# Edge attributes handed over turned and summed into the score bank, with 14 equal edge blocks

**Trace summary.** How to read it: one execution, slowest core, us unless ns; L and a number is a source line. 1 busy time by engine, 2 the same in 40 slices (tenths; PEclk the granted TensorE clock), 3 DMA queues, 4 the chain that set the end, 5 groups by cost and what they waited for, 6 DMA issues and landing times. The chain is left out here.

```text
span 2077.1 us, 34701 instructions
## 1 busy us (share of the span) xinstructions
PE 1358.6 (65%) x10549; PEld 1216.9 (59%) x10549; DVE 1123.1 (54%) x3773; ACT 608.7 (29%) x1158; POOL 955.9 (46%) x1001
## 2 busy tenths in 40 slices
PE   1978463664654565465466353788289999989685
PEld 1944263654554464465365353677279989879564
DVE  4658566676676666667666575466322222222256
ACT  2346403303312312321321100122034434434341
POOL 0055537766766766766767750066512222222100
PEclk9999675775776776676677576888589999999887
DMA  7279625445534534544544420357722232242282
GB/s 250 90 248 377 181 73 148 126 117 140 148 104 139 152 103 132 152 112 127 152 106 116 106 75 0 109 160 260 200 74 66 70 96 71 84 156 71 69 263 89
DMA packets 171090, 275.76 MB, mean 133 GB/s; under 512 B 36064, under 2 KB 115948, under 8 KB 170796
## 3 DMA queue, kind: packets, MB, share of 16 engines
q0 software_dynamic: 47552, 130.73, 22.1%
q1 hardware_dynamic: 113290, 130.98, 20.6%
q10 hardware_dynamic: 10114, 12.39, 1.9%
HBM read 230.85 MB, written 43.96 MB: 132 GB/s over the span
## 5 line engine op out<-in xcount | busy, mean ns | idle before, releaser
L799 POOL DMA_INDIRECT rows<-xn_rows,srcT x784 | 753.2, 961 | 356.9 <-issue 241.5
L1167 PE MATMUL g_pA<-g_place,rows 128*128 128x128 f32 x3136 | 385.7, 290 | 55.2 <-DVE g_place L997 55.2
L1167 PEld LDWEIGHTS g_pA<-g_place,rows 128*128 128x128 f32 x3136 | 382.7, 206 | 59.0 <-DVE g_place L997 59.0
L1593 POOL DMA_INDIRECT results<-x_res,x_place x108 | 105.9, 980 | 341.7 <-DVE x_res L1656 336.3
L1578 ACT ACTIVATE x_hid<-x_pH,b_sb 128x128 f32<-128x128 f32 x432 | 158.5, 368 | 242.0 <-PE x_pH L1617 217.1
L997 DVE TENSOR_SCALAR g_place<-g_ramp,relT,g_alphaS 128x128 f32<-128x128 f32 x784 | 216.5, 356 | 12.1 <-DVE g_basew L982 9.6
L1617 PEld LDWEIGHTS x_pH<-x_xT,w_sb 128*128 128x128 f32 x1728 | 211.7, 194 | 15.1 <-issue 8.9
L1623 PE MATMUL x_pY<-w_sb,x_hid 128*128 128x256 f32 x864 | 214.4, 391 | 7.1 <-DVE x_res L1656 7.1
L1617 PE MATMUL x_pH<-x_xT,w_sb 128*128 128x128 f32 x1728 | 214.8, 278 | 3.9 <-issue 2.2
L1096 PE MATMUL g_pR<-score_bits,g_onehot 128*128 128x49 bf16 x2352 | 109.8, 213 | 135.5 <-ACT g_onehot L1042 135.2
L1096 PEld LDWEIGHTS g_pR<-score_bits,g_onehot 128*128 128x128 bf16 x2352 | 97.4, 116 | 158.8 <-ACT g_onehot L1042 157.1
(11 more groups left out here) (297 smaller groups left out, 1915.2 us busy)
## 6 DMA issues: line engine op xcount, KB each, us to landing
rows<-in_edge_attr SPq DMA_DIRECT2D x49, 512.0 KB, 8.4
g_low<-low_digits SPq DMA_DIRECT2D x98, 256.0 KB
x_rows<-rows_by_expert SPq DMA_DIRECT2D x109, 129.0 KB
rows<-xn_rows,srcT POOLq DMA_INDIRECT x784, 2.8
f_res<-results SPq DMA_DIRECT2D x13, 896.0 KB, 13.6
w_sb<-in_w ACTq DMA_DIRECT2D x18, 512.0 KB, 5.2
w_sb<-in_w SPq DMA_DIRECT2D x14, 512.0 KB, 11.4
xn_rows<-rows SPq DMA_DIRECT2D x7, 903.0 KB, 5.2
```

The costliest lines, as they stand in the source:

```text
L799: pool.indirect_dma_start(s.rows[:, t % RING, :], None, s.xn, bass.IndirectOffsetOnAxis(ap=s.srcT[:, t:t + 1], axis=0)).then_inc(ring[t % ...
L1167: last = pe.matmul(sums_of(n)[:, c, :], s.rows[:, (t + m) % RING, c * P:(c + 1) * P], place[:, n % 4 * WT_TILES + m, :], start=(m == 0 and ...
L1593: pool.indirect_dma_start(s.results, bass.IndirectOffsetOnAxis(ap=place[:, 0:1], axis=0), res[:, :], None).then_inc(res_out, 16)
```

**Starting point.**

- time, median of 3 runs: 2083.28 us (2081.37 to 2083.29)
- the profiled execution's own time: 2078.94 us
- its span in the trace: 2077.1 us
- TensorE matmul busy: 1358.6 us, 65%
- VectorE busy: 1123.1 us, 54%
- GpSimd busy: 955.9 us, 46%
- ScalarE busy: 608.7 us, 29%
- moved by DMA: 275.76 MB
- mean granted TensorE clock: 0.802 of full speed

**Reference program.**

```python
# N, E, D, ED = 6250, 100000, 256, 64; edges come sorted by dst
xn = layernorm(x)
z = xn @ W.T
logits = z[src] @ a_src + z[dst] @ a_dst + edge_attr @ a_e
e = leaky_relu(logits, 0.2)
alpha = segment_softmax(e, dst)                  # max, exp, sum by destination
gnn = segment_sum(alpha[:, None] * z[src], dst)
mix = per_head_normed_kv(xn) + xn                # 8 heads of 32, one K^T V over all nodes
x1 = x + gnn + mix
y = x1 + moe_top2_of_16(layernorm(x1))           # residual and norm around the experts
```

**Patch.** The host hands over the edge attributes also as a turned array (two tiles of 64 attributes on the 128 partitions), W turned, and the source and destination indices by columns. The stage that worked out all attribute products ahead of the loop is gone. Each block loads its turned attributes (28 pairs of tiles), and 28 matmuls with a sliding window over a padded weight column add them into the bank to which the source scores are then added by a matmul with the identity. `constants` and `node_rows` become one function, `front`, with ScalarE normalising, the copies shared between ScalarE and VectorE, and the node scores worked out by sliding weights as well, as lines, and turned back. There are 14 blocks of 56 tiles. ScalarE builds a block's seven lookup chunks after the exponentials of the block before, and issues their loads itself. Three head batches are done in block 0 and one in each of blocks 1 to 10, after the block's lookups. Zeroing `agg` moves from `constants` into block 0. For unsorted edges the rest stays in `sort_edges`.

```diff
-BLOCKS = [56] * 13 + [32, 16, 8]
+BLOCKS = [56] * 14
 ...
 # sync, per block
+            def load_attr(b, B):
+                if b:
+                    sp.wait_ge(attr_done, b)
+                sp.dma_start(attr[:, 0:B.R // 2, :], s.attr_turned[:, B.t0 // 2 * P:(B.t0 + B.R) // 2 * P].rearrange("p (m e) -> p m e", e=P)).then_inc(attr_in, 16)
 ...
+        PER = RM // TC
+        heads_of = [tuple(range(3))] + [(b + 2,) for b in range(1, len(batches) - 2)]
 # vector
             for b, B in enumerate(every):
-                if b < len(batches):
-                    heads_a(b, len(batches[b]))
                 segments(b, B.R)
-                for c in chunks_of[b]:
+                for c in range(b * PER, (b + 1) * PER):
                     lookup(c)
-                if b < len(batches):
-                    heads_b(b, len(batches[b]))
-                    heads_c(b, len(batches[b]))
-                if b == len(batches):
+                for i in heads_of[b]:
+                    heads_a(i, len(batches[i]))
+                    heads_b(i, len(batches[i]))
+                    heads_c(i, len(batches[i]))
+                if b == HEADS_END:
                     products_of_heads()
                 softmax(b, B.R)
                 consume(b, B)
 # scalar
             def build(c):
-                act.wait_ge(low_in[c % 4], 16 * (c // 4) + 16)
+                act.wait_ge(low_in[c % 3], 16 * (c // 3) + 16)
                 act.wait_ge(hot_ready, c) if c else None
-                act.activation(far[:, :], low[:, c % 4, :], ACT.Abs, bias=neg_p[:, 0:1]).then_inc(low_used, 1)
-                act.wait_ge(low_used, c + 1)
+                if 1 <= c and c + 2 < CHUNKS:
+                    load_low(c + 2)
+                act.activation(low[:, c % 3, :], low[:, c % 3, :], ACT.Abs, bias=neg_p[:, 0:1]).then_inc(low_far, 1)
+                act.wait_ge(low_far, c + 1)
                 if c >= 2:
                     act.wait_ge(rows_done, c - 1)
-                act.activation(onehot[:, c % 2, :], far[:, :], ACT.Relu, scale=-1.0, bias=one[:, 0:1]).then_inc(hot_ready, 1)
+                act.activation(onehot[:, c % 2, :], low[:, c % 3, :], ACT.Relu, scale=-1.0, bias=one[:, 0:1]).then_inc(hot_ready, 1)
 ...
                 act.activation(ex[0:B.R, :], fwd[0:B.R, :], ACT.Exp).then_inc(exp_done, 1)
+                if more_chunks:
+                    for k in range(PER):
+                        build(c + k)
 # tensor, per block
                 line_of(R, dst_f[0:R, 0:1], dst_f[0:R, P:W1]).then_inc(keys_done, 1)
-                for c in chunks_of[b]:
-                    look(c)
+                c = b * PER
+                for k in range(c, c + 2):
+                    look(k)
+                pe.wait_ge(keys_read, b + 1)
+                pe.wait_ge(attr_in, 16 * b + 16)
+                for m in range(R // 2):
+                    at = RM - 2 - 2 * m
+                    last = pe.matmul(pScore(0, R), s.apad[:, at:at + R], attr[:, m, :], start=(m == 0), stop=False)
+                last.then_inc(attr_done, 1)
+                for k in range(c + 2, (b + 1) * PER):
+                    look(k)
 ...
-                pe.transpose(pScore(0, R), ssrc[:, 0:R], s.ident[:, :])
+                pe.matmul(pScore(0, R), ssrc[:, 0:R], s.ident[:, :], start=False, stop=True)
                 pe.transpose(pScore(1, R), dst_score[:, B.t0:B.t0 + R], s.ident[:, :]).then_inc(score_done, 1)
 # host
+    def turned(a):
+        return a.reshape(ET // 2, 2, P, ED).transpose(1, 3, 0, 2).reshape(2 * ED, ET // 2 * P)
```

More of the change, by code:

```diff
@@ L148, in build @@
             s.unsorted = eb("unsorted", [1, 1], I32)
+            s.tiles_max = max(BLOCKS)
+            s.apad = eb("apad", [P, 2 * s.tiles_max - 2], F32)
             s.rows = eb("rows", [P, RING, HW], F32)
[L150 to L154, removed]
+            last_slots = s.rows[:, RING - HERE_SLOTS:RING, :].rearrange("p r d -> p (r d)").bitcast(I32)
+            s.here = last_slots[0:RP, 0:RG * P].rearrange("p (g e) -> p g e", g=RG)
+            s.scores = s.rows[:, RING - 1, 0:2 * NT].rearrange("p (k j) -> p k j", j=2)
+            s.edges = last_slots[0:1, RG * P:RG * P + 2 * NG].rearrange("a (k g) -> a k g", k=2)
+            front(s)
             sort_edges(s)
-            node_rows(s)
             edges_to_nodes(s)
@@ L196, in scope, with front @@
     return ctx, sb, ps, sem
-def constants(s):
+def front(s):
     nc = s.nc
@@ new lines, in front @@
+        apad_in = sb("c_apad_in", [P, 1], F32)
+        stats = sb("n_stats", [P, G, 6], F32)
+        mv = sb("n_mv", [P, 2, G, 2], F32)
+        std = sb("n_std", [P, 2, G], F32)
+        rstd = sb("n_rstd", [P, 2, G], F32)
+        shift = sb("n_shift", [P, 2, G], F32)
+        eps = sb("n_eps", [P, 1], F32)
+        spare = sb("n_spare", [P, 1], F32)
+        xnT = sb("n_xnT", [P, 2, DC, P], F32)
+        lines = sb("n_lines", [PAD, 2, P], F32)
+        pT = [ps(f"n_pT{j}", [P, DC, P]) for j in range(2)]
@@ new lines, in front @@
+        pS = [ps(f"n_pS{j}", [PAD, P]) for j in range(2)]
+        pC = [ps(f"n_pC{j}", [P, PAD]) for j in range(2)]
+        pF = ps("n_pF", [P, 512])
+        pw = pF[:, 0:DC * 2].rearrange("p (c k) -> p c k", c=DC)
+        p_falls = pF[0:1, 256:256 + RP]
+        p_flag = pF[:, 511:512]
+        ramps, const_link, ident_ready, w_in, wpad_zero, wsd_ready, wpad_ready, none_set, none_out = map(
+            sem, ["c_ramps", "c_link", "c_ident", "c_w_in", "c_wpad_zero", "c_wsd", "c_wpad", "c_none_set", "c_none_out"])
@@ L245, in _ @@
                     act.dma_start(a_sb[:, c, k:k + 1], s.A[0, k * D + c * P:k * D + (c + 1) * P].rearrange("(p a) -> p a", a=1),
[L246 to L249, removed]
+                                  allow_slow_non_contiguous=True).then_inc(w_in, 16)
+            for i in range(3, TURNS, 2):
+                load_x(act, i)
@@ new lines, in _ @@
+            for k in range(2):
+                act.dma_start(apad_in[k * ED:(k + 1) * ED, :], s.A[0, 2 * D:2 * D + ED].rearrange("(p a) -> p a", a=1),
+                              allow_slow_non_contiguous=True).then_inc(a_in, 16)
+            act.dma_start(s.srcT[:, :], s.src_cols).then_inc(cols_in, 16)
+            act.dma_start(s.dst_c[:, :], s.dst_cols).then_inc(cols_in, 16)
+            act.dma_start(s.dst_by.rearrange("(p e) a -> p (e a)", p=P), s.dst[0:EP].rearrange("(p e) -> p e", p=P)).then_inc(copied, 16)
@@ new lines, in _ @@
+            root(0)
+            for i in range(TURNS):
+                if i + 1 < TURNS:
+                    root(i + 1)
+                act.wait_ge(rstd_ready, i + 1)
+                for q in range(G):
+                    k = i * G + q
+                    act.activation(row(k), row(k), ACT.Identity, scale=rstd[:, i % 2, q:q + 1], bias=shift[:, i % 2, q:q + 1]).then_inc(xn_ready, 1)
+                    if q == 1 and i:
+                        to_line(i - 1)
+                    if q and (k - 1) % 2 == 0:
+                        copy(k - 1)
+                if (i * G + G - 1) % 2 == 0:
+                    copy(i * G + G - 1)
@@ new lines, in _, with stat, aggregate @@
+            dve.tensor_scalar(s.blockmask[:, :], fbf[:, :], pbf[:, 0:1], None, ALU.is_equal)
+            dve.memset(one_row[:, :], 1.0)
+            def stat(i, q):
+                if q == 0:
+                    dve.wait_ge(x_in[i], 16)
+                return dve.bn_stats(stats[:, q, :], row(i * G + q))
+            def aggregate(i, last):
+                link(last)
+                dve.memset(spare[:, :], 0.0)
+                for q in range(G):
+                    last = dve.bn_aggr(mv[:, i % 2, q, :], stats[:, q, :])
+                last.then_inc(mv_ready, 1)
+                dve.wait_ge(mv_ready, i + 1)
@@ new lines, in beside @@
+            def beside(i):
+                dve.wait_ge(score_T, i + 1)
+                dve.tensor_copy(s.scores[:, i * G:(i + 1) * G, :], pC[i % 2][:, :].rearrange("p (q k) -> p q k", k=2)).then_inc(kept, 1)
+                dve.wait_ge(kept, i + 1)
+                dve.wait_ge(xn_ready, (i + 1) * G)
+                dve.tensor_copy(s.rows[:, i * G:(i + 1) * G, D:HW], s.scores[:, i * G:(i + 1) * G, :]).then_inc(row_ready, 1)
+            for i in range(2):
+                for q in range(G):
+                    last = stat(i, q)
+                aggregate(i, last)
+                if i == 0:
+                    factors(0)
@@ new lines, in _ @@
+            dve.wait_ge(wpad_zero, 1)
+            dve.wait_ge(wsd_ready, 1)
+            dve.tensor_copy(wpad[:, :, PAD - 2:PAD], pw).then_inc(wpad_ready, 1)
+            for i in range(TURNS):
+                if i + 1 < TURNS:
+                    factors(i + 1)
+                for q in range(G):
+                    k = i * G + q
+                    if i + 2 < TURNS:
+                        last = stat(i + 2, q)
+                    if q and (k - 1) % 2 == 1:
+                        copy(k - 1)
+                    if q == 4 and i:
```

(199 more changed lines are left out.)

555 lines of the change are left out of this document (174 added, 381 removed).

**Effect.** The kernel now needs 5.9% less time.

The changed kernel takes 1958.13 us (median of 4 runs, 1956.33 to 1960.91) against 2082.32 us for the kernel before (median of 4, 2081.12 to 2083.29); the ratio is 0.9405, 95% interval 0.9389 to 0.9421, a gain of 124 us. The forecast was 1986 us with 1945 to 2022: the direction and the range hold, the gain is 27 us larger than the 97 us of the sum.

The account below looks back on a forecast made before the run. The prediction took the edge part to decide the time: first sums 94 us earlier, some 20 us lost in the loop, about 20 us given back at the tail, stated as minus 97 us, so 1986 us, range 1945 to 2022.

Parts of the forecast that it names:

- the 97 us of the sum: Edge part: the last sums would end near 1203 us instead of about 1300, minus 97 us, giving 1986 us.
- The start: Before the edge loop: without the attribute stage and with a fused front, first sums near 187 us, 94 us earlier.
- The steady loop: Blocks with heads: segments and lookups 20 to 21.5 us, heads about 12, 77.5 us a block, some 20 us lost over ten.
- Two one-hot pairs built ahead: Lookups of each block: worth about 5 us, but attribute matmuls of 6.7 us behind the second lookup hold later builds.
- GpSimd's rate: Steady loop: GpSimd could do 70 us and waits for sums only 40.6 us in 560, so it is no help.
- The tail: End of edge loop: dropping three short blocks' softmax latencies gives back about 20 us; last three blocks take 66 to 76 us.
- The rival: Edge blocks: ScalarE's attribute transfers and lookup loads stretch each of 14 blocks by 8 us, giving 2090 us; slower: 0.02.

**Why the prediction was right, and by how much it was short.**

**The main cause.** The stage that worked out all edge attributes ahead of the loop stood between the front and the first block. The first 52 gathers and 14 lookup chunks ran beside it, and GpSimd then waited 33.5 us for its sums, but that wait did not hold block 0 up: the last of its 56 gathers was issued at 227 us. VectorE did. It ended the stage's last sums at 223 us, stood 10.5 us for the rows of the first heads, whose load was issued only at 232 us, behind the storing of the attribute sums, and then needed until 266.8 us for heads, segments and seven lookups up to block 0's scores. With that stage alone left out, the kernel before began its first weighted sums 70.6 us earlier (280.7 to 210.1 us), ended its last ones 76.8 us earlier (1306.5 to 1229.7 us) and took 1999 us instead of 2083. That is the largest part of the 124 us. The fused front (33 us, by difference) and the equal blocks (23 us, with that edit alone) are the rest, less 9 us that ten blocks of the changed kernel take more (762.9 us) than ten blocks of the kernel before without any attribute work (753.8 us). The changed kernel does the attributes inside the blocks, where its own gains nearly pay for them: its steady block takes 76.9 us against 76.0 us.

**The start.** I said that the first sums move from 281 to 187 us, 94 us; they moved from 280.7 to 176.8 us, 103.9 us. The reason holds, but the sizes were off. The first gather came at 83.75 us, where I had 87. And I let the first block end only after seven lookups and three batches of heads, near 168 us, whereas VectorE ended the heads at about 153 us and the scores waited for the 56 gathered tiles (ScalarE's copy stood 10.10 us for them, until 161.3 us). From the scores to the sums it took 14.1 us, not the 16 that I had, and my own working (168 and 16) gives 184, not 187. Block 0 is bound by its gathers, one every 1.32 us on average, so what brings the first gather forward should bring the first sums forward. Between the kernel before without its attribute stage and the changed kernel the first gather moved from 119.42 to 83.75 us and the first sums from 210.07 to 176.76 us.

**The steady loop.** I said that lookups would be held to 20 to 21.5 us by the attribute matmuls behind the second one, that the heads would take 12 us, and that a block would cost 77.5 us with heads, 20 us lost over ten. The trace shows 20.5 us, 12.1 us, and 76.9 us a block from block 0 to block 9. The loss was 3.9 us only, though the 28 matmuls took 8 us a block where I had put 6.7 (0.24 us each, by no row that I showed). I had taken one block of 75.3 us for the base, where the mean is 76.0, and counted ten full batches of heads, where the tenth holds one node tile and its block took 70.3 us. This is the term that made the forecast short by the most, about 16 us. The start adds 10 us and the tail 4; the three terms as I wrote them (94, less 20, plus 20) add up to 94 us, not to the 97 of the sum, which leaves the 27 us by which it was short.

**Where the loop's own gain went.** Two one-hot pairs built ahead should have made a block shorter, and it didn't get shorter. With 27 of the 28 attribute matmuls left out, segments and lookups fell from 20.5 to 16.3 us and a block to 73.5 us; with all 28 moved behind the last lookup they fell to 16.3 us as well, a block to 71.7 us and the kernel to 1911.9 us. In the kernel before they took 20.3 us. So the loop does gain some 4 us on this stretch, which fits the building ahead (no run took that alone out), and the place of 8 us of matmuls in the middle of the lookups ate it: ScalarE's next build stood 4.17 us behind them.

**GpSimd's rate.** I said that GpSimd's gathers were not the limit, because they could do a block in 70 us and waited for the sums. In the changed kernel that holds: the block got shorter when TensorE's matmuls were moved, with the gathers unchanged. It is close behind, though: with the attribute matmuls moved behind the lookups a block took 71.7 us, and the gathers waited 0.3 us for the sums in 590 us, against 44.5 us in the same stretch of the changed kernel. With the matmuls moved, ScalarE waited 9.4 to 10.6 us for gathered rows in each of the last three blocks, which have no heads: there the gathers set the pace.

**The tail.** I gave the short blocks of 32, 16 and 8 tiles about 20 us; the stretch from block 10 to the end fell by 24.4 us, and 14 equal blocks alone, in the kernel before, made that stretch 243.0 us (266.8 before, 242.5 after the change). The block of 32 tiles paid 13.5 us of softmax between its scores and its sums for 18.9 us of sums, the block of 8 tiles 12.6 us for 8.8 us. The last blocks without heads took 68 to 72 us, inside the 66 to 76 that I gave.

**The rival.** The way to a slower kernel that I named was that attribute transfers and ScalarE's own lookup loads stretch each of 14 blocks by 8 us (on 1986 us that would be 2098 us, not the 2090 that I wrote). Nothing of the kind is seen: a block grew by 0.9 us, and with all these transfers in place but the attribute matmuls behind the lookups it took 71.7 us.

The attribute stage and the tail were each tested by one edit. That the fused front is worth 33 us rests on the difference of two traces; no run put the new front alone into the kernel before, so this part is argued and not shown.

**What to carry to other kernels.**

A stage that only prepares data for a pipelined loop is worth moving into the loop even if each block gets no faster: over ten blocks the loop, with its own gains, took 3.9 us more, and work that had held the first sums back by 70.6 us was gone from in front of it. What the work costs inside the loop hangs on its place. Put such work on an engine at a point where the engines that feed the block's chain are busy with something else: moved from between the lookups to behind them, the same 28 matmuls made a block 5.3 us shorter, and the block was then no longer than with 27 of them left out. And a block's fixed latency (13 us of softmax) is a reason against short last blocks when the next stage can't begin before the last one ends.

**What the runs showed of the hardware.**

With 27 of a block's 28 attribute matmuls left out, the block was longer (73.5 us) than with all 28 moved behind the last lookup (71.7 us). Segments and lookups took the same 16.3 us in both; most of the difference lies in the heads' matmuls that follow. Stretches of the kernel with the matmuls moved, the columns being the stretch, its length, busy us of TensorE, its weight loads, VectorE, ScalarE and GpSimd (count), granted clock, DMA share and GB/s:

```profile
581.35:588.70 7.35, 7.35 (x58) 7.11 (x56) 5.61 (x9) 2.57 (x3) 5.70 (x6) 0.85 0.39 101
589.86:591.90 2.04, 2.04 (x17) 1.92 (x18) 0.00 (x0) 0.90 (x1) 1.67 (x2) 1.00 1.18 387
```

and of the changed kernel, which does them behind the second lookup:

```profile
610.00:617.60 7.60, 0.00 (x0) 0.00 (x0) 6.03 (x10) 4.16 (x5) 5.87 (x6) 0.50 0.45 119
617.60:621.40 3.80, 3.77 (x17) 3.55 (x17) 0.00 (x0) 0.00 (x0) 2.83 (x3) 0.50 1.08 438
```

The heads' 16 matmul records took 2.05 us at a granted clock of 1.00 (2.4 GHz), 1.2 us after the attribute matmuls, and 3.81 us at 0.50 (1.2 GHz), after TensorE had done nothing for 7.6 us. With 27 of the 28 attribute matmuls left out they took 3.50 us, again after an idle stretch (8.44 us). So the work that ran just ahead gave back 1.5 to 1.8 us a block to the heads. The Trainium skill, in "TensorE: Matmul & The Clock Gate", Part 1, says that "the default state is throttled, and activity releases the throttle"; the traces agree, with these two clocks.
